# Column sums placed before the last signed products, a shorter VectorE program, and the last mask fetched in three pieces

## The chip, the cores and the metric

One core of a Trainium2 chip runs the kernel. The metric is the device time in microseconds (us) of one execution; lower is better. Five engines work side by side: TensorE (PE in the profile, its weight loads PEld), VectorE (DVE), ScalarE (ACT), GpSimd (POOL) and SyncE (SP), which here only issues transfers. Transfers run on the core's 16 DMA engines.

## What is computed

```python
# x (32,32,512), coeff (32), condition (32), mask (32,512,512) int32, W (512,512), b (512), weights (16,32,32)
output = einsum('bsi,oi->bso', x, W) + b
sign = 2 * mask - 1
diff = einsum('bsi,bio->bso', x, sign)
x = x + output + diff * coeff[:, None, None]
Wc = weights[condition]                      # (32, 32, 32)
x = x + einsum('bct,bcd->bdt', x, Wc)
```

## The kernel before, in words

There are B = 32 batches of S = 32 rows with D = 512 columns. The masks are int32, 1 MB for each batch, 32 MB in all. Everything else that is read comes to some 3 MB, and 2 MB are written. Four batches make a group (BG = 4, G = 8 groups).

For a batch b, VectorE turns the mask (`raw`) into `sgn` = 2c·mask − c in the function `convert` (L280), which takes column slices 0 to 3 of 512 each. TensorE adds four products of x with W and the identity (`linear`, L352) and four products of x with `sgn` (`signed`, L357) in one PSUM bank of `acc`. Each of the four uses its own 32 columns of the array. ScalarE copies the bank to `x1` (`evacuate`, L224). After the four batches of a group TensorE forms the column sums of the small weights, which scale the bias (`gat`, L382), and then four products with the gathered small weights (`second`, L362), three of which end with one increment of `mix_done` and the fourth with another. VectorE's `finish` (L284) adds the bias and writes `y`. The last group is finished and stored in two parts: 96 partitions (batches 28 to 30) and 32 partitions (batch 31).

Every engine has its own program, and semaphores order them. SyncE issues W, both halves of x, then the masks in order into eight slots. From mask 8 on it waits before each issue until TensorE has finished with the slot (`acc_done`). The stores stand behind all masks in its program. The last mask comes as two halves (L150), on `half_landed`. Near the end ScalarE helps VectorE: it converts slice 3 of mask 30 and slice 1 of mask 31 (`convert_slice`, L228). GpSimd prepares `x_now` (L194) and `w2_now` (L200) for each group, which TensorE awaits on `staged`.

The head, before the loop over groups, transposes W and x on TensorE (L312, L321), forms the per-batch factors `twice_c` and `minus_c` on VectorE (L259, L260), adds the identity to W (L265), broadcasts the bias (L340), and gathers the small weights (L344), which VectorE transposes into `w2` in two steps (L273). The small weights come by a DMA of ScalarE's queue (L209) that waits until VectorE has cleared the tile (`cw`, L244).

## Time and profile before

| What | us |
|---|---|
| Time, median of 3 runs (lowest to highest) | 99.87 (99.68 to 100.23) |
| The profiled execution's own time | 99.79 |
| Its span, from first to last instruction | 97.9 |
| TensorE busy | 85.3 |
| VectorE busy | 55.4 |
| ScalarE busy | 25.5 |
| GpSimd busy | 20.9 |

The span is read from the trace; some 1.9 us of the execution's time lie outside it. A group of rows names a line of the kernel, the engine, the tile written and the tiles read; names that hold digits are shown without them (`x` stands for `x1`, `w` for `w2`). The idle time of an engine ahead of a group is in brackets, with what ended it.

### The profile page before, as it was taken

What the parts mean: (1) busy time and instruction counts of PE and PEld (TensorE: products, weight loads), DVE (VectorE), ACT (ScalarE), POOL (GpSimd) and SP (SyncE); (2) the same over time, 40 slices, a digit from 0 to 9 for tenths busy, and PEclk for the clock granted to TensorE, in tenths of its full rate; (3) what the DMA queues carried; (4) which work ended last, traced back from release to release, by engine and by line L of the source; (5) the groups of instructions that cost most, each with busy time, mean ns of one, the idle gap of its engine ahead of it and who ended that gap; (6) DMA issues with size and microseconds to landing.
All of it is one profiled execution on the core that took longest, in us unless ns stands there. A gap on an engine that the chain in (4) does not pass through costs nothing.

```text
span 97.9 us, 1561 instructions
## 1 busy us (share of the span) xinstructions
PE 85.3 (87%) x648; PEld 35.8 (37%) x648; DVE 55.4 (57%) x54; ACT 25.5 (26%) x39; POOL 20.9 (21%) x27
## 2 busy tenths in 40 slices
PE   0069999985999999999999999999979987999850
PEld 0068983102224353453435245344214411432200
DVE  3020825089952990895297377566558555856350
ACT  0500184001322242132224304222321222229310
POOL 6921020009502500600250061025002500000000
PEclk9999999859999999999999999999999999999998
DMA  2999999999999999999999999999999999999963
GB/s 34 388 416 425 425 422 415 419 422 422 425 425 422 425 419 415 422 419 429 425 419 422 422 422 419 419 429 425 425 412 425 422 412 425 425 412 396 404 232 111
DMA packets 6391, 38.88 MB, mean 397 GB/s; under 512 B 741, under 2 KB 741, under 8 KB 2038
## 3 DMA queue, kind: packets, MB, share of 16 engines
q1 hardware_dynamic: 6352, 38.80, 96.4%
q10 hardware_dynamic: 38, 0.07, 0.2%
q14 instruction: 1, 0.01, 0.0%
HBM read 36.77 MB, written 2.10 MB: 397 GB/s over the span
## 4 chain that ended last, share of the span: by engine, by line
PE 48%; DMA 38%; DVE 9%; issue 2%; SPq 0%
DMA raw<-in_mask_Bx4096x_ik_dram 33%; PE acc L357 16%; PE acc L352 14%; DMA x<-in_L_cond_W_dram 5%; PE mix L362 5%; PE acc L312 4%; PE mix L344 4%; DVE sgn L280 3%; DVE wT L265 2%; PE acc L321 2%; DVE y L284 2%; PE gat L382 1%; PE gat L340 1%; DVE w L273 1%; PE gat L317 1%
## 5 line engine op out<-in xcount | busy, mean ns | idle before, releaser
L280 DVE TENSOR_SCALAR sgn<-raw,twice_c,minus_c 128x2048 f32<-128x2048 int32 (+3 forms) x33 | 41.8, 1300 | 10.8 <-DMA raw<-in_mask_Bx4096x_ik_dram 10.8
L357 PE MATMUL acc<-sgn,x_now 128*32 128x512 f32 x256 | 39.9, 596 | 3.2 <-DVE sgn L280 3.1
L352 PE MATMUL acc<-wT,x_now 128*32 128x512 f32 x256 | 42.1, 608 | 0.0
L224 ACT ACTIVATE x<-acc 128x512 f32<-128x512 f32 x32 | 19.1, 597 | 54.8 <-PE acc L357 54.8
L357 PEld LDWEIGHTS acc<-sgn,x_now 128*32 128x32 f32 x256 | 10.4, 109 | 22.8 <-DVE sgn L280 14.6
L352 PEld LDWEIGHTS acc<-wT,x_now 128*32 128x32 f32 x256 | 12.2, 111 | 16.8 <-issue 14.6
L194 POOL COPY x_now<-xT 128x512 f32<-128x512 f32 x8 | 5.9, 739 | 44.6 <-PE mix L362 38.7
L284 DVE SCALAR_TENSOR_TENSOR y<-bias_all,gat,mix 128x512 f32<-128x512 f32 (+2 forms) x9 | 6.8, 754 | 14.9 <-PE mix L362 14.8
L362 PE MATMUL mix<-x,w_now 128*32 128x512 f32 x64 | 12.1, 605 | 0.0
L200 POOL COPY w_now<-w 128x128 f32<-128x128 f32 x8 | 10.2, 1270 | 8.4 <-DVE w L273 7.3
L312 PE MATMUL acc<-ident,x 128*128 128x128 f32 x16 | 3.7, 420 | 5.7 <-DMA x<-in_L_cond_W_dram 5.7
L312 PEld LDWEIGHTS acc<-ident,x 128*128 128x128 f32 x16 | 3.3, 224 | 5.7 <-issue 5.7
L382 PEld LDWEIGHTS gat<-ones,w_now 32*128 32x128 f32 x16 | 2.3, 182 | 6.7 <-issue 6.7
L273 DVE STREAM_TRANSPOSE w<-mix 128x512 f32<-128x512 f32 x2 | 1.9, 1030 | 3.4 <-PE mix L344 3.4
L344 PE MATMUL mix<-x,onehot 128*128 128x512 f32 x4 | 3.7, 1054 | 0.0
L362 PEld LDWEIGHTS mix<-x,w_now 128*32 128x32 f32 x64 | 2.3, 108 | 2.6 <-ACT x L224 2.5
L213 ACT ACTIVATE xT<-mix 128x1024 f32<-128x1024 f32 x1 | 1.0, 1027 | 8.1 <-PE mix L321 8.1
L382 PE MATMUL gat<-ones,w_now 32*128 32x1 f32 x16 | 3.0, 256 | 0.0
L246 DVE TENSOR_SCALAR wrap<-cond_row 1x32 f32<-1x32 int32 x1 | 0.2, 170 | 4.7 <-DMA bias_row<-in_L_cond_b_dram 4.7
L269 DVE COPY xT<-acc 128x1024 f32<-128x1024 f32 x1 | 1.2, 1224 | 2.4 <-PE acc L321 2.4
L265 DVE TENSOR_TENSOR wT<-acc,sgn 128x1024 f32<-128x1024 f32 x2 | 2.3, 1214 | 0.0
L321 PE MATMUL acc<-ident,sgn 128*128 128x128 f32 x16 | 2.2, 289 | 0.2 <-DVE wT L265 0.2
(32 smaller groups left out, 24.0 us busy)
## 6 DMA issues: line engine op xcount, KB each, us to landing
raw<-in_mask_Bx4096x_ik_dram SPq DMA_DIRECT2D x31, 1024.0 KB, 14.2
sgn<-in_x_dram SPq DMA_DIRECT2D x2, 1024.0 KB, 8.3
out_dram<-y SPq DMA_DIRECT2D x7, 256.0 KB, 17.2
x<-in_L_cond_W_dram SPq DMA_DIRECT2D x1, 1024.0 KB, 4.9
raw<-in_mask_Bx4096x_ik_dram SPq DMA_DIRECT2D x2, 512.0 KB, 16.6
out_dram<-y SPq DMA_DIRECT2D x1, 192.0 KB, 2.1
x<-in_L_cond_weights_dram ACTq DMA_DIRECT2D x1, 64.0 KB, 5.9
out_dram<-y SPq DMA_DIRECT2D x1, 64.0 KB, 2.0
```

The lines of the kernel that those rows point to most:

```text
L194: nc.gpsimd.tensor_copy(x_now[:, g % 2, :, :], xT[:, :, P * g:P * g + P]).then_inc(staged, BG // 2)
L200: nc.gpsimd.tensor_copy(w2_now[:, g % 2, :].rearrange("p (b d) -> p b d", b=BG), w2[:, BG * g:BG * g + BG, :]).then_inc(staged, BG // 2)
L224: return nc.scalar.activation(x1[:, b % SLOTS, :], acc[:, b % BG, :], ACT.Copy)
L265: nc.vector.tensor_tensor(wT[:, t:t + 2, :], acc[:, t:t + 2, :], ones_w.rearrange("p (t o) -> p t o", t=T)[:, t:t + 2, :], ALU.add)\
L280: return nc.vector.tensor_scalar(sgn[:, b % SLOTS, lo:hi], raw[:, b % SLOTS, lo:hi], twice_c[:, b:b + 1], minus_c[:, b:b + 1], ALU.mult, A ...
L284: nc.vector.scalar_tensor_tensor(y[p0:p1, g, :], bias_all[p0:p1, :], gat[p0:p1, g % 2, 0:1], mix[p0:p1, g % 2, :], ALU.mult, ALU.add).then ...
L312: last = nc.tensor.transpose(acc[:, t, :].rearrange("p (a q) -> p q a", q=T)[:, q, :], w_in[:, q, :].rearrange("p (a t) -> p t a", t=T)[:, ...
L344: last = nc.tensor.matmul(mix[:, n, :], onehot[:, :, :].rearrange("n t b -> n (t b)"), cw.rearrange("n (c d) -> n d c", c=C)[:, n * NCOND: ...
L352: nc.tensor.matmul(acc[S * t:S * t + S, j, :], x_now[:, g, t, S * j:S * j + S], wT[:, t, :], start=True, stop=False)
L357: last = nc.tensor.matmul(acc[S * t:S * t + S, j, :], x_now[:, g, t, S * j:S * j + S], sgn[:, BG * g + j, D * t:D * t + D], start=False, s ...
L362: return nc.tensor.matmul(mix[S * j:S * j + S, g, :], w2_now[:, g, C * j:C * j + C], x1[:, BG * g + j, :], start=True, stop=True)
L382: nc.tensor.matmul(gat[:, g, 0:1], w2_now[0:C, g, :], ones[0:C, 0:1], start=True, stop=True)
```

## The change

It has these parts.

- **Column sums.** In the loop of TensorE, the column sums of a group stand before the signed products of the group's last batch, not behind them. The waits on `x1_ready` before the third batch's signed products are gone, and one stands before the last batch's.
- **Last masks.** The last mask comes in three pieces: slices 0 and 1, slice 2, slice 3. VectorE converts the first and the third piece, ScalarE the second. ScalarE no longer converts a slice of mask 30, so that VectorE converts all of it.
- **VectorE's program.** The clearing of the small weights' tile moves to GpSimd. `twice_c` and `minus_c` come from one operation with a table of factors, which GpSimd fills. The copy of a part of x from PSUM moves to ScalarE. The transposition of the gathered weights becomes one operation and stands behind the third mask's conversion. Waits for two semaphores in one place are removed. The program as built is 71 instructions of 64 bytes long before and 64 after, with the barriers at its ends. The second `finish` of the last group is the 65th instruction before and the 58th after. SyncE, ScalarE and GpSimd have 61, 57 and 62 instructions before, and 62, 57 and 58 after; TensorE has 438 and 440.
- **GpSimd.** The identity for W is built in `y`, not in `sgn`; TensorE's first transposition now waits for it; the small weights' tile is cleared behind it; `x_now` of a group waits for `y_ready` instead of `mix_done`.

```diff
-            for n in range(2):
-                lo = 2 * D * n
-                sp.dma_start(raw[:, SLOTS - 1, lo:lo + 2 * D], mask_v[B - 1, :, lo:lo + 2 * D])\
-                    .then_inc(half_landed[n], 16)
+            for n, (t0, t1) in enumerate(PIECES):
+                lo, hi = D * t0, D * t1
+                sp.dma_start(raw[:, SLOTS - 1, lo:hi], mask_v[B - 1, :, lo:hi]).then_inc(piece_landed[n], 16)
...
+            for n, factor in enumerate([2.0, -1.0]):
+                nc.gpsimd.memset(factors[:, n, :], factor)
...
+            nc.gpsimd.memset(cw, 0.0).then_inc(cw_zero, 1)
...
-                    pool.wait_ge(mix_done, 2 * g - 2)
+                    pool.wait_ge(y_ready, g - 1)
...
-            nc.vector.memset(cw, 0.0).then_inc(cw_zero, 1)
...
+            nc.vector.tensor_tensor(coeffs[:, :, :], gat[:, 1, B:2 * B].unsqueeze(1).to_broadcast([P, 2, B]),
+                                    factors[:, :, :], ALU.mult).then_inc(coeff_ready, 1)
...
-            dve.wait_ge(xtr_done, 2 * T)
-            nc.vector.tensor_copy(xT[:, 2:T, D:2 * D], acc[:, 2:T, :]).then_inc(xT_dve, 1)
```

On VectorE the head looks like this before: the copy of x, two transpositions, and only then the first masks.

```order
6 L259 TENSOR_SCALAR twice_c<-gat 128x32
7 L260 TENSOR_SCALAR minus_c<-gat 128x32
8 L265 TENSOR_TENSOR wT<-acc,sgn 128x1024 [waits wT_done,ones_w_ready]
9 L265 TENSOR_TENSOR wT<-acc,sgn 128x1024 [waits wT_done]
10 L269 COPY xT<-acc 128x2x512 [waits xtr_done]
11 L273 STREAM_TRANSPOSE w2<-mix 128x16x32 [waits gather_done] x2
12 L280 TENSOR_SCALAR sgn<-raw,twice_c,minus_c 128x2048 [waits mask_landed0,coeff_ready]
```

And so after:

```order
5 L250 TENSOR_TENSOR coeffs<-gat,factors 128x64
6 L255 TENSOR_TENSOR wT<-acc,y 128x1024 [waits wT_done]
7 L255 TENSOR_TENSOR wT<-acc,y 128x1024 [waits coeff_ready]
8 L262 TENSOR_SCALAR sgn<-raw,coeffs 128x2048 [waits mask_landed0]
9 L262 TENSOR_SCALAR sgn<-raw,coeffs 128x2048 [waits mask_landed1]
10 L262 TENSOR_SCALAR sgn<-raw,coeffs 128x2048 [waits mask_landed2]
11 L275 STREAM_TRANSPOSE w2<-mix 128x32x32 [waits gather_done]
```

Three conversions now stand before the transposition, which waits for TensorE's gather.

On TensorE, the end of a group before, with what each row waits for:

```order
51 L379 REGISTER_ALU [waits x1_ready]
52 L357 MATMUL acc<-sgn,x_now 32x512 [waits signs]
53 L357 MATMUL acc<-sgn,x_now 32x512 x3
54 L382 MATMUL gat<-ones,w_now 128x1 [waits staged]
55 L362 MATMUL mix<-x,w_now 32x512 [waits x1_ready]
56 L362 MATMUL mix<-x,w_now 32x512 x2
57 L362 MATMUL mix<-x,w_now 32x512 [waits x1_ready]
```

The same place after:

```order
52 L363 MATMUL gat<-ones,w_now 128x1 [waits staged]
53 L341 MATMUL acc<-sgn,x_now 32x512 [waits signs,x1_ready]
54 L341 MATMUL acc<-sgn,x_now 32x512 x3
55 L346 MATMUL mix<-x,w_now 32x512 [waits x1_ready]
56 L346 MATMUL mix<-x,w_now 32x512 x2
57 L346 MATMUL mix<-x,w_now 32x512 [waits x1_ready]
```

The column sums have changed places with the four signed products, and nothing stands between these and the second products any more.

On VectorE, the end of the program before:

```order
49 L280 TENSOR_SCALAR sgn<-raw,twice_c,minus_c 128x1536 [waits mask_landed6]
50 L280 TENSOR_SCALAR sgn<-raw,twice_c,minus_c 128x512 [waits half_landed0]
51 L280 TENSOR_SCALAR sgn<-raw,twice_c,minus_c 128x1024 [waits half_landed1]
52 L284 SCALAR_TENSOR_TENSOR y<-bias_all,gat,mix 96x512 [waits mix_done]
53 L284 SCALAR_TENSOR_TENSOR y<-bias_all,gat,mix 32x512 [waits mix_done]
```

and after:

```order
46 L262 TENSOR_SCALAR sgn<-raw,coeffs 128x2048 [waits mask_landed6]
47 L262 TENSOR_SCALAR sgn<-raw,coeffs 128x1024 [waits piece_landed0]
48 L262 TENSOR_SCALAR sgn<-raw,coeffs 128x512 [waits piece_landed2]
49 L266 SCALAR_TENSOR_TENSOR y<-bias_all,gat,mix 96x512 [waits mix_done]
50 L266 SCALAR_TENSOR_TENSOR y<-bias_all,gat,mix 32x512 [waits mix_done]
```

The conversion of mask 30 grows from 1536 columns to 2048, and the one behind the last landing shrinks from 1024 to 512.

## Rows read from the trace of the kernel before

**Rows 1.** Page, part 2: 40 slices; DMA busy tenths, then GB/s.
```profile
DMA  2999999999999999999999999999999999999963
GB/s 34 388 416 425 425 422 415 419 422 422 425 425 422 425 419 415 422 419 429 425 419 422 422 422 419 419 429 425 425 412 425 422 412 425 425 412 396 404 232 111
```

**Rows 2.** Chain that ended last, from 90 us: start, us, what.
```profile
73.56 17.04 DMA raw<-in_mask_Bx4096x_ik_dram
...
90.62 0.82 DVE sgn L280
...
91.49 1.06 PE acc L357 x8
92.56 0.31 PE gat L382 x2
92.87 1.02 PE mix L362 x6
...
93.91 0.75 DVE y L284
```

**Rows 3.** Timeline, 88 to 95.5 us: start, us, engine, line, operation, [idle <-releaser].
```profile
88.10 1.08 DVE L280 TENSOR_SCALAR sgn<-raw,twice_c,minus_c 128x1536 f32<-128x1536 int32 x1 [1.15 <-DMA raw<-in_mask_Bx4096x_ik_dram]
...
89.23 1.07 PE L357 MATMUL acc<-sgn,x_now 128*32 128x512 f32 x8
89.38 0.82 ACT L228 ACTIVATE sgn<-raw,minus_c,twice_c 128x512 f32<-128x512 int32 x1
89.38 0.55 DVE L280 TENSOR_SCALAR sgn<-raw,twice_c,minus_c 128x512 f32<-128x512 int32 x1 [0.20 <-DMA raw<-in_mask_Bx4096x_ik_dram]
...
90.12 1.04 PE L352 MATMUL acc<-wT,x_now 128*32 128x512 f32 x8
...
91.49 1.06 PE L357 MATMUL acc<-sgn,x_now 128*32 128x512 f32 x8 [0.33 <-DVE sgn L280]
...
92.49 0.38 PE L382 MATMUL gat<-ones,w_now 32*128 32x1 f32 x2
92.62 0.60 ACT L224 ACTIVATE x<-acc 128x512 f32<-128x512 f32 x1 [1.66 <-PE acc L357]
...
92.80 1.52 PE L362 MATMUL mix<-x,w_now 128*32 128x512 f32 x8
93.27 0.14 PEld L362 LDWEIGHTS mix<-x,w_now 128*32 128x32 f32 x2 [0.33 <-ACT x L224]
...
94.69 0.77 DVE L284 SCALAR_TENSOR_TENSOR y<-bias_all,gat,mix 32x512 f32<-32x512 f32 x1
95.49 0.32 SPq L159 DMA_DIRECT2D out_dram<-y  x1
```

**Rows 4.** Conversion of a full mask late in the run, timeline of VectorE.
```profile
85.61 1.35 DVE L280 TENSOR_SCALAR sgn<-raw,twice_c,minus_c 128x2048 f32<-128x2048 int32 x1
```

**Rows 5.** DMA queues in the stretch 95.66 to 95.68 us.
```profile
q14 instruction: 1, 0.01, 202.5%
```

**Rows 6.** Stretches: length, five engines' busy us, PEclk, DMA share, GB/s.
```profile
96.30:96.80 0.50, 0.00 (x0) 0.00 (x0) 0.00 (x0) 0.00 (x0) 0.00 (x0) 1.00 0.57 156
96.81:96.96 0.15, 0.00 (x0) 0.00 (x0) 0.00 (x0) 0.00 (x0) 0.00 (x0) 1.00 0.00 0
96.96:97.15 0.19, 0.00 (x0) 0.00 (x0) 0.00 (x0) 0.00 (x0) 0.00 (x0) 0.91 0.06 22
```

**Rows 7.** DMA packets in the stretch 96.96 to 97.15 us.
```profile
DMA packets 3, 0.00 MB, mean 22 GB/s; under 512 B 1, under 2 KB 1, under 8 KB 3
```

**Rows 8.** Stretches, columns as in rows 6.
```profile
5.00:88.00 83.00, 79.35 (x609) 34.53 (x613) 50.50 (x48) 20.91 (x33) 16.82 (x18) 0.98 1.01 421
88.20:90.05 1.85, 1.77 (x17) 0.33 (x13) 1.53 (x2) 1.85 (x3) 0.00 (x0) 1.00 1.02 404
90.60:93.00 2.40, 2.07 (x21) 0.60 (x16) 0.81 (x1) 0.74 (x2) 0.00 (x0) 1.00 1.05 405
```

**Rows 9.** Timeline of the head, 0 to 26 us.
```profile
1.96 0.56 ACTq L209 DMA_DIRECT2D x<-in_L_cond_weights_dram  x1
...
1.64 1.80 POOL L174 MEMSET sgn<- 128x2048 f32 x1
...
3.59 1.91 POOL L177 TENSOR_SCALAR_AFFINE_SELECT sgn<-sgn 128x2048 f32<-128x2048 f32 x1
5.72 3.29 PEld L312 LDWEIGHTS acc<-ident,x 128*128 128x128 f32 x16 [5.72 <-issue]
...
7.90 0.35 POOL L182 TENSOR_SCALAR x<-x 128x32 f32<-128x32 f32 x1 [2.40 <-DMA x<-in_L_cond_weights_dram]
...
16.18 3.69 PE L344 MATMUL mix<-x,onehot 128*128 128x512 f32 x4
...
23.00 1.07 PE L357 MATMUL acc<-sgn,x_now 128*32 128x512 f32 x8 [1.27 <-DVE sgn L280]
```

**Rows 10.** DMA issues: out, in, count, KB each, us to landing (median).
```profile
raw<-in_mask_Bx4096x_ik_dram SPq DMA_DIRECT2D x31, 1024.0 KB, 14.2
...
x<-in_L_cond_weights_dram ACTq DMA_DIRECT2D x1, 64.0 KB, 5.9
...
out_dram<-y SPq DMA_DIRECT2D x1, 64.0 KB, 2.0
```

**Rows 11.** The masks' issues (L146): from issue to landing.
```profile
DMA to landing us min/median/max: 9.2/14.2/24.8
```

More of the change, by code:

```diff
@@ L42, in cond_resid_kernel @@
     LAST = G - 1
+    PIECES = [(0, 2), (2, 3), (3, 4)]
     GAP = P // NCOND
@@ L373, in _ @@
                     pe.wait_ge(staged, turn + (first + BG // 2))
-                    for j in range(BG):
+                    for j in range(BG - 1):
                         linear(g, j)
-                        if j >= 2:
-                            pe.wait_ge(x1_ready, turn + (first + j - 1))
                         pe.wait_ge(signs, turn + (first + j + 1))
                         signed(g, j)
+                    linear(g, BG - 1)
                     pe.wait_ge(staged, turn + (first + BG))
                     nc.tensor.matmul(gat[:, g, 0:1], w2_now[0:C, g, :], ones[0:C, 0:1], start=True, stop=True)
+                    pe.wait_ge(x1_ready, turn + (first + 2))
+                    pe.wait_ge(signs, turn + (first + BG))
+                    signed(g, BG - 1)
                     pe.wait_ge(x1_ready, turn + (first + BG - 1))
```

77 lines of the change are left out of this document (30 added, 47 removed).

## The prediction, made before the result was known

> **What bounds the kernel now.** First the slices of the span: the DMA engines are full from the second slice to the 38th, at 400 to 429 GB/s, save two slices near both ends [rows 1]. So the masks' stream sets when the last mask is there, and the middle of the run has no say in the end as long as this stream never runs dry. Then the chain that ended last: from 90.62 us on it no longer holds the stream but a serial tail: conversion, signed products, column sums, second products, two finishes [rows 2]. Then the timeline of that tail [rows 3], which shows how close its parts lie to others: TensorE sits idle only 0.33 us before the last signed products, and ScalarE's evacuation ends just before the last second product. Last the transfers behind the last finish [rows 5 to 7]. The tail from 90.62 to the span's end at 97.9 is 7.3 us; only there can this change move the time, unless it breaks the stream at the head.
>
> **The tail on TensorE.** Mask 30 is now converted by VectorE alone. A full conversion takes 1.35 us late in the run [rows 4] and the 1536 columns took 1.08 [rows 3], so its signed products start 0.27 later: 89.23 + 0.27 = 89.50. Their start to that of the next linear products was 90.12 − 89.23 = 0.89, so linear products of mask 31 start at 90.39. Now come the column sums. Before, they started 1.00 behind the start of the four products ahead (92.49 − 91.49), and what followed started 0.31 later still (92.80) [rows 3]. Placed behind the linear products they give 90.39 + 1.00 + 0.31 = 91.70 as the earliest start of the last signed products.
>
> Is the data there by then? The last piece lands when the last half did. Its conversion of 512 columns takes 0.55 instead of 0.81 [rows 3], which gives 90.62 + 0.55 + 0.05 = 91.22. The smaller pieces cost little: with halves and stores of small packets the stream ran at 404 and 405 GB/s, against 421 with whole masks [rows 8], so 0.5 MB more in the smaller form costs 0.05 us at most: 91.27. The DMA: Bandwidth & Descriptors page of the Trainium skill (section Specifications) puts the smallest transfer for full rate at 512 B; by it this term is zero, and the sum stays as it is. ScalarE's slice lands 0.25 MB earlier, some 0.6 us before the last, and takes 0.82 [rows 3]: 90.0 + 0.8 = 90.8. It then evacuates mask 30 up to 91.4, before the second products ask for it. So the last signed products start at 91.70 and not at 91.49: TensorE's order, no longer the landing, ends last there.
>
> Behind them nothing stands before the second products. These start 0.88 later, at 92.58, instead of 92.80: 0.22 earlier. The first finish was 93.91 − 92.80 = 1.11 behind their start, so it runs 93.69 to 94.44. But the fourth second product waits for ScalarE: the evacuation started 1.13 behind the start of the signed products (92.62) and the product 0.65 behind that (93.27) [rows 3]. Now 92.83 and 93.48. Before, the products ended 1.52 behind 92.80, at 94.32, which is 1.05 behind 93.27; now 94.53, and the second finish starts at 94.58, where it started at 94.69. **Term one: 0.11 us gained.** The column sums leave the tail (0.31), but 0.20 of it comes back by way of the late start. Bounds: if the column sums follow linear products at the spacing of ordinary products (0.89 instead of 1.00), the last signed products start at 91.59 and the term is 0.22; if the switch of shape costs another 0.11, it is zero. I take the middle, since both spacings are read from the same shapes.
>
> **The instruction packet.** At 95.67 the trace has one packet of the instruction queue, 8 KB (0.01 MB in the row); its share of that stretch (202.5% of 0.02 us on 16 engines) makes 0.65 us on one DMA engine [rows 5]. It comes 0.98 us behind the start of the second finish (94.69) [rows 3], which is VectorE's 65th instruction, so I read it as VectorE's program passing its 64th. It falls in front of the last two stores. The last store is 64 KB, two 2 KB packets on each engine. The stretches show that everything else has gone by 96.81, then nothing moves for 0.15 us, and then two packets and the small one that signals the end follow by 97.14 [rows 6, 7]. One engine, held up by 8 KB of code, ends the kernel. The others' signals are in by some 96.80. With 64 instructions VectorE's last one is the wait in the closing barrier, and it can't pass it before the stores are done; SyncE, ScalarE and GpSimd, with 57 to 62, show no such packet in the span. **Term two: 97.14 − 96.80 = 0.34 us gained**, bounded by 0 (the packet stays) and by some 0.4 (the scatter of the other engines' ends).
>
> The Trainium skill speaks against this term: its page Runtime: NRT & Kernel Launch, section Instruction fetch mechanics, says that instruction memory is refilled in blocks of 16 KiB, 256 instructions. By it neither 71 nor 64 reaches a boundary, the packet is not VectorE's, and the sum is term one alone. The packet in the row is 8 KB and comes at the 65th instruction, which is why I hold to the row.
>
> **The head.** VectorE starts on the masks before the gather instead of behind the transposition, so the first signed products need not wait until 23.00 but can follow the first linear ones, near 16.18 + 3.69 + 0.86 = 20.7 [rows 9]: 2.3 us earlier. TensorE then catches up with the stream earlier and waits for masks instead: the stream was full already [rows 1], so this is worth zero. The added waits: TensorE's first transposition waits for the identity for W, which ended at 5.50 and now has two small fills ahead of it, against 5.72, when W is there [rows 9]: 0 to 0.1 us, hidden by the same stream. The clearing of the small weights' tile is now on GpSimd behind it, 0.9 us (half of the 1.80 for twice the columns), so ScalarE's DMA leaves at some 6.6 instead of 1.96. ScalarE's table load queues behind that wait, but its first copy comes 5 us later. With the same 5.9 us to landing [rows 10] and 0.35 for the identity, the gather's operand is ready at 12.9, before 16.18. The copy of x on ScalarE and the one transposition (two of 1.0 each before) hide in the head or beside the stream in the same way. GpSimd's `x_now` now waits for a finish, 0.75 us more in a group that leaves it a whole group's time: nothing.
>
> **Sum.** Against the profiled execution, 99.79: 0.11 + 0.34 = 0.45, to 99.34, its span to 97.4. The median of the runs is 99.87, 0.08 above; so I forecast 99.42 us in the median. A measurement of this kernel can tell about 0.5% from no change, which is 0.5 us: the forecast lies just inside.
>
> **Rivals.**
> 1. The packet stays (another engine's, or VectorE's program still fetches it). For: the rule above, and TensorE's 438 instructions show no packet of their own in the span. Then term one alone: 99.76. Chance 0.2.
> 2. The column sums hide better, or the freed conversions let more of them overlap: term one at 0.22 or above with the packet gone: 99.3 or below. Chance 0.08.
> 3. Slower, by the same packet: the fetch is not gone but moved behind the closing barrier, where nothing hides it. From the second finish's start to the packet's end it took 95.67 + 0.65 − 94.69 = 1.6 us. If VectorE pays that within the 1.9 us outside the span, the time is 99.42 + 1.6 = 101.0; if half of it is hidden beside the others' closing work, 100.2. It decides as soon as VectorE is the last engine through its closing instructions. Against: three engines with 57 to 62 instructions pass the same point behind the barrier already, so the wait would be in the time before. Chance 0.07.
> 4. Slower, at the head: the small weights' DMA, issued behind eight masks, waits for them as masks wait for each other (14.2 median, 24.8 at most) [rows 11]. Eleven 1 MB transfers keep the stream fed until 2.5 + 11.53 MB / 421 GB/s = 29.9, and a transfer takes 2.0 to land [rows 10], so mask 8 must be issued by some 28. First signed products end at 6.6 + L + 0.35 + 3.69 + 0.86 + 1.07 = 12.6 + L. At 14.2 this is 26.8, no loss; from 15.4 on the stream runs dry; at 24.8 it loses 9 us. The nearest row is 5.9, of the same DMA. Chance 0.03.
>
> **How the numbers follow.** The forecast itself has 0.62, from 99.2 to 99.6 with the bounds of both terms and the runs' scatter; 0.27 of it lies below 99.37, beyond the 0.5%. With rival 2 this makes 0.35 for faster by over 0.5%. Slower by over 0.5% has rivals 3 and 4: 0.10. The rest, 0.55, is within 0.5%. The range reaches from 99.1 (the upper bounds of both terms, 0.62, with a little scatter) to 99.9 (rival 1 with no gain from term one), and leaves out the slower rivals.
>
> **What would show it.** In the changed kernel's trace: signed products of mask 31 starting 0.2 later than 91.49 with no wait for VectorE; column sums ahead of them; second products 0.88 behind; the second finish 0.11 earlier against the last landing; no packet of the instruction queue before the last store's end, and the last store landing in 1.7 us instead of 2.0. First signed products near 20.7 with the DMA slices unchanged. I am wrong if the packet is still there, if the last signed products still wait for the landing, or if a DMA slice before the 36th falls below 390 GB/s.

## The result, and the profile after

The changed kernel takes 100.43 us in the median of 20 runs (100.01 to 101.56), the kernel before 100.0 in 20 runs beside them (99.53 to 100.78): a ratio of 1.0054, 95% interval 1.0027 to 1.0080. It is slower by about half a microsecond, and outside the range of the forecast. The profiled execution took 101.06 us, its span 98.2. (Ratios are formed from the single runs without those in a slower state, and not from the medians, so the two can differ, most in experiments 9 and 11.)

The stream is as it was. The page's DMA slices after, which answer to [rows 1]:

```profile
DMA  2999999999999999999999999999999999999961
GB/s 27 400 425 427 404 424 424 420 417 424 424 417 420 420 427 424 427 420 414 427 424 424 414 417 427 427 427 420 417 420 427 420 410 424 424 413 385 408 239 53
```

From the second slice to the 38th only the 37th is below 400, with 385 where the kernel before has 396. The last piece of mask 31 is converted from 90.66 us; before, the last half was from 90.62 [rows 2]. Neither the head nor the smaller pieces moved the end of the stream.

The head, from the timeline (start, us, engine, line, operation, idle time and releaser), which answers to [rows 9]:

```profile
6.54 0.55 ACTq L207 DMA_DIRECT2D x<-in_L_cond_weights_dram  x1
...
11.95 0.35 POOL L184 TENSOR_SCALAR x<-x 128x32 f32<-128x32 f32 x1 [5.44 <-DMA x<-in_L_cond_weights_dram]
...
16.07 3.68 PE L328 MATMUL mix<-x,onehot 128*128 128x512 f32 x4
...
20.57 1.04 PE L341 MATMUL acc<-sgn,x_now 128*32 128x512 f32 x8
```

The small weights' DMA leaves at 6.54 and its identity is added at 11.95, well ahead of the gather at 16.07. TensorE begins the signed products at 20.57, where it began at 23.00.

The tail, from the same view, answering to [rows 3]:

```profile
89.45 1.06 PE L341 MATMUL acc<-sgn,x_now 128*32 128x512 f32 x8 [0.26 <-DVE sgn L262]
...
90.02 0.81 ACT L229 ACTIVATE sgn<-raw,coeffs 128x512 f32<-128x512 int32 x1 [1.04 <-DMA raw<-in_mask_Bx4096x_ik_dram]
90.34 1.04 PE L336 MATMUL acc<-wT,x_now 128*32 128x512 f32 x8
...
90.66 0.55 DVE L262 TENSOR_SCALAR sgn<-raw,coeffs 128x512 f32<-128x512 int32 x1 [0.51 <-DMA raw<-in_mask_Bx4096x_ik_dram]
...
91.31 0.38 PE L363 MATMUL gat<-ones,w_now 32*128 32x1 f32 x2
...
91.62 1.06 PE L341 MATMUL acc<-sgn,x_now 128*32 128x512 f32 x8
...
92.50 1.95 PE L346 MATMUL mix<-x,w_now 128*32 128x512 f32 x8
...
93.59 1.66 DVE L266 SCALAR_TENSOR_TENSOR y<-bias_all,gat,mix 96x512 f32<-96x512 f32 x2 [2.38 <-PE mix L346]
...
95.28 0.33 SPq L160 DMA_DIRECT2D out_dram<-y  x1
```

The column sums stand ahead of the last signed products, these wait for no conversion any more (no releaser in their row), and the last store is issued at 95.28 instead of 95.49: 0.21 us gained. Counted from the start of the last conversion, the store is issued after 4.62 us instead of 4.87, so 0.25 us are gained there. And yet the span ends 0.3 later. What follows the issue, first the DMA queues in the stretch 96.33 to 96.35 us, then two stretches (length, five engines' busy us, PEclk, DMA share, GB/s) and the packets from 96.84 to 97.2:

```profile
q14 instruction: 1, 0.01, 161.2%
```

```profile
96.30:96.55 0.25, 0.00 (x0) 0.00 (x0) 0.00 (x0) 0.00 (x0) 0.00 (x0) 1.00 0.43 115
96.56:96.84 0.28, 0.00 (x0) 0.00 (x0) 0.00 (x0) 0.00 (x0) 0.00 (x0) 1.00 0.00 0
```

```profile
DMA packets 3, 0.00 MB, mean 11 GB/s; under 512 B 1, under 2 KB 1, under 8 KB 3
```

The instruction packet has not gone. It comes at 96.34 instead of 95.67 [rows 5], and takes 161.2% of 0.02 us on 16 engines = 0.52 us. Before, it began 0.18 us behind the last store's issue; now 1.05. Everything else has gone by 96.55, nothing but the instruction packet moves for 0.28 us, and then, where that packet ends, one engine brings its two 2 KB packets and the signal (before: 0.15 us of stillness [rows 6]). The last row of SyncE's waits, before and after (us, times, longest):

```profile
SPq L52 <- DMA out_dram<-y: 1.6, 1, 1.6
```

```profile
SPq L54 <- DMA out_dram<-y: 2.2, 1, 2.2
```

The balance of the two profiled spans, from single records: store issue −0.21; issue to the end of the last data packet 1.66, now 1.91 (+0.25); from there to the span's end 0.71, now 1.04 (+0.34). Together +0.38 us. Over all runs the changed kernel's span has a mean of 98.39, and the kernel before, beside the experiments, 98.0 to 98.3; where both ran side by side on one chip (experiment 13), it is 98.34 against 98.00.

The rest of the loss lies outside the span: 1.74 to 1.99 us in 11 of the 20 runs, 2.55 to 2.96 in the other 9, mean 2.25, against a mean of 1.87 to 1.94 in the kernel before beside the experiments. That is some +0.34 here, but only +0.08 in experiment 13 (1.98 against 1.90). The spans of the 20 runs of the kernel before are not on record, so how the half microsecond divides between the two parts is not settled.

### The profile page after: what moved, and what is told of

It is laid out like the page before. It is cut to its first block, busy times and chain, and to the rows that moved or that the text cites. A ratio compares the mean times of both kernels' runs of the same rounds, so it can differ in the third digit from the quotient of the medians.

```text
span 98.2 us, 1559 instructions
## 1 busy us (share of the span) xinstructions
PE 86.8 (88%) x648; PEld 35.7 (36%) x648; DVE 55.1 (56%) x50; ACT 25.7 (26%) x39; POOL 24.5 (25%) x30
## 4 chain that ended last, share of the span: by engine, by line
PE 68%; DMA 18%; DVE 5%; POOL 5%; issue 1%; POOLq 0%
PE acc L341 23%; PE acc L336 21%; DMA raw<-in_mask_Bx4096x_ik_dram 18%; PE mix L346 10%; PE acc L296 4%; PE mix L328 4%; DVE wT L255 2%; PE acc L305 2%; POOL y L178 2%; PE gat L363 2%; POOL y L176 2%; DVE sgn L262 1%; PE gat L324 1%; DVE y L266 1%; PE gat L301 1%
## 5 line engine op out<-in xcount | busy, mean ns | idle before, releaser
L262 DVE TENSOR_SCALAR sgn<-raw,coeffs 128x2048 f32<-128x2048 int32 (+2 forms) x33 | 43.8, 1346 | 14.7 <-DMA raw<-in_mask_Bx4096x_ik_dram 14.7
L336 PE MATMUL acc<-wT,x_now 128*32 128x512 f32 x256 | 43.8, 594 | 0.0
L195 POOL COPY x_now<-xT 128x512 f32<-128x512 f32 x8 | 10.8, 1347 | 39.0 <-DVE y L266 37.9
L346 PE MATMUL mix<-x,w_now 128*32 128x512 f32 x64 | 15.6, 595 | 0.0
L341 PEld LDWEIGHTS acc<-sgn,x_now 128*32 128x32 f32 x256 | 9.3, 108 | 14.9 <-DVE sgn L262 7.4
L198 POOL COPY w_now<-w 128x128 f32<-128x128 f32 x8 | 8.2, 1024 | 7.8 <-DVE w L275 7.8
L346 PEld LDWEIGHTS mix<-x,w_now 128*32 128x32 f32 x64 | 3.2, 109 | 10.9 <-ACT x L223 6.2
L255 DVE TENSOR_TENSOR wT<-acc,y 128x1024 f32<-128x1024 f32 x2 | 2.3, 1216 | 0.0
L305 PEld LDWEIGHTS acc<-ident,sgn 128*128 128x128 f32 x16 | 2.0, 211 | 0.8 <-issue 0.8
L211 ACT ACTIVATE xT<-acc 128x1024 f32<-128x1024 f32 x2 | 2.0, 1025 | 0.9 <-PE acc L305 0.9
```

The lines of the kernel that those rows point to most:

```text
L195: nc.gpsimd.tensor_copy(x_now[:, g % 2, :, :], xT[:, :, P * g:P * g + P]).then_inc(staged, BG // 2)
L198: nc.gpsimd.tensor_copy(w2_now[:, g % 2, :].rearrange("p (b d) -> p b d", b=BG), w2[:, BG * g:BG * g + BG, :]).then_inc(staged, BG // 2)
L262: return nc.vector.tensor_scalar(sgn[:, b % SLOTS, lo:hi], raw[:, b % SLOTS, lo:hi], twice_c[:, b:b + 1], minus_c[:, b:b + 1], ALU.mult, A ...
L305: last = nc.tensor.transpose(bank.rearrange("p (i r) -> p r i", r=T)[:, r, :], x_in[:, n, D * r:D * r + D].rearrange("p (a t) -> p t a", t ...
L336: nc.tensor.matmul(acc[S * t:S * t + S, j, :], x_now[:, g, t, S * j:S * j + S], wT[:, t, :], start=True, stop=False)
L341: last = nc.tensor.matmul(acc[S * t:S * t + S, j, :], x_now[:, g, t, S * j:S * j + S], sgn[:, BG * g + j, D * t:D * t + D], start=False, s ...
```

## The experiments

"Delay" is the time from the last store's issue to the start of the 8 KB instruction packet, "cost" the time from that issue until SyncE goes on. A delay and a cost are read from one profile each. "Long" are runs with over 2.3 us outside the span; the kernel before has 10 of them in 141 runs. A mean span is that of all runs of an experiment. "Fills" are one-element memsets at the start of VectorE's program, where it waits anyway; each is one instruction more.

**1. Three instructions fewer on VectorE.** The three small operations on the condition's index went to GpSimd.

```diff
+nc.gpsimd.tensor_copy(cond_f[:, :], cond_row[:, :]).then_inc(table_step, 1)
+nc.gpsimd.tensor_scalar(wrap[:, 0:B], cond_f[:, :], 0.0, float(NCOND), ALU.is_lt, ALU.mult)
...
-dve.wait_ge(small_landed, 48)
-nc.vector.tensor_scalar(wrap[:, 0:B], cond_row[:, :], 0.0, float(NCOND), ALU.is_lt, ALU.mult)
```

> The changed kernel with VectorE's three small operations on the conditions (1 partition, 32 elements) moved to GpSimd, which does them in four; VectorE's program has 61 instructions instead of 64, GpSimd's 62, the tail is untouched. Theory A (the code packet is VectorE's: it asks for it when it comes to the last of 64 instructions, and the packet holds up the last store): no packet of the instruction queue before the last store has landed; the last store takes some 1.6 us from issue to the end of its packets instead of 1.9; span 97.5 to 97.7 instead of 98.2 to 98.6, time 0.6 us below the changed kernel, ratio to the kernel before 0.995 to 1.000. Rival B (another engine's packet, or one that comes with the end of any program): the packet is still at 96.3, span 98.2 to 98.6, ratio 1.003 to 1.008. Also open: in 9 of 19 runs of the changed kernel 2.5 to 2.9 us lie outside the span, in the others 1.7 to 2.0. If the packet causes this too, all runs are at 1.7 to 2.0 here.

Measured: 100.82 us, 1.0081 (1.0041 to 1.0120), mean span 98.29, 5 of 8 long. The packet is still there, at 96.86 with a delay of 1.34, and the cost is 2.70. A second profile of the changed kernel, in experiment 13, has nearly the same (a delay of 1.36, a cost of 2.75), so this run doesn't show that the packet comes later with 61 instructions than with 64. It shows that a shorter program doesn't remove it. The issue and the queue's row (stretch 96.855 to 96.875):

```profile
95.52 0.32 SPq L161 DMA_DIRECT2D out_dram<-y  x1
```

```profile
q14 instruction: 1, 0.01, 106.9%
```

**2. and 3. Many more: 80 on the changed kernel, 83 on the kernel before.**

```diff
+for n in range(16):
+    nc.vector.memset(spare[:, n:n + 1], 0.0)
 dve.wait_ge(small_landed, 48)
```

(and `range(12)` in the kernel before)

> The changed kernel with 16 tiny fills (1 element each) at the start of VectorE's program, where it waits for the first transfers anyway: 80 instructions instead of 64, so that the 64th is a conversion near 65 us. Theory A: the packet comes there, in the middle of the masks' stream, and not at the end; the last store is free; span 97.5 to 97.7, ratio 0.995 to 1.000. Rival B: the packet stays at 96.3 and the span at 98.2 to 98.6, ratio 1.003 to 1.008.

> The kernel before with 12 such fills at the start of VectorE's program: 83 instructions instead of 71. Theory A: the packet, at 95.67 in the kernel before, moves some 10 us or more ahead; the last store ends 0.3 us earlier, span 97.5, ratio 0.995 to 0.998. Rival B: the packet stays near 95.7, the span at 97.9, ratio 1.000 within 0.002.

Measured: 100.28, 1.0036 (1.0003 to 1.0070), mean span 98.03, 6 of 12 long; and 99.93, 0.9994 (0.9961 to 1.0027), mean span 98.08, none long. In both the packet now falls in mid-stream, at 60.13 and 52.18, and the last store costs 1.62 and 1.66 only: so it was the packet that made it 1.99 and 2.58. But the last data came later. Experiment 3, timeline:

```profile
91.30 0.81 DVE L283 TENSOR_SCALAR sgn<-raw,twice_c,minus_c 128x1024 f32<-128x1024 int32 x1 [0.69 <-DMA raw<-in_mask_Bx4096x_ik_dram]
```

That was 90.62 before [rows 2], and the store's issue is at 96.16 instead of 95.49. One engine of the sixteen stays behind from the packet on until the last mask. Each mask's landing is signalled by the sixteen engines one by one, and in experiment 3 the last of these signals comes 0.01 to 0.06 us behind the one before it in every mask up to 50.7 us, and 0.70 to 0.77 us behind it in every mask from 53.9 on; in experiment 2 the step is from 0.01 to 0.81. What the end gained, the stream gave back.

**4. The column sums put back**, all else as changed.

```diff
-pe.wait_ge(staged, turn + (first + BG))
-nc.tensor.matmul(gat[:, g, 0:1], w2_now[0:C, g, :], ones[0:C, 0:1], start=True, stop=True)
 ...
 signed(g, BG - 1)
+pe.wait_ge(staged, turn + (first + BG))
+nc.tensor.matmul(gat[:, g, 0:1], w2_now[0:C, g, :], ones[0:C, 0:1], start=True, stop=True)
```

> The changed kernel with the column sums behind the last signed products of a group again; all else, VectorE's 64 instructions too, is as changed. By the row of the changed kernel (second store issued at 95.28, against 95.49 before) the new place of the sums is a gain: here the last signed products start at 91.3 instead of 91.6, the second products 0.1 later, both stores 0.1 later, time 0.1 us (0.001) above the changed kernel. The packet stays behind the second finish in either theory. If the column sums' place were what made the changed kernel slower, this one would be 0.4 us faster than it, at a ratio of 1.000 to the kernel before.

Measured: 99.73, 1.0005 (0.9969 to 1.0041), mean span 97.88, 4 of 12 long. The issue is at 95.35, delay 0.85, cost 2.22. Without the step that was to shorten the tail, the span is shorter by 0.3 us in the profiles and by 0.5 in the means. The issue is 0.07 later than in the changed kernel, but so is the last landing, by 0.09 (conversion from 90.75 instead of 90.66): counted from the last conversion's start it takes 4.60 us here and 4.62 there. The new place of the column sums gains nothing at the issue, and with it the packet is later by 0.2 and the cost higher by 0.36.

**5. and 6. Seven and ten fills** on the changed kernel, which makes VectorE's program 71, as before, and 74.

```diff
+for n in range(7):
+    nc.vector.memset(spare[:, n:n + 1], 0.0)
 dve.wait_ge(small_landed, 48)
```

> The changed kernel with 7 tiny fills at the start of VectorE's program: 71 instructions, as before the change, with the second finish of the last group as the 65th. All else as changed. Theory C (the code packet's place against the last two stores makes the span: in the middle of the stream it makes one DMA engine lag for the rest, at 95.67 it costs 0.34 us, behind 96.2 it costs 0.6 us and more): the packet comes some 1.0 us behind the start of the second finish, near 95.5, with the first of the two stores; span 97.6 to 97.8, 0.6 below the changed kernel. Rival D (the order of the column sums itself costs the 0.5 us of span between e4 and the changed kernel): the packet's place changes nothing, span 98.2 to 98.6.

> The same with 10 fills: 74 instructions, the first finish of the last group near the 65th place. Theory C: the packet comes near 94.6 to 94.9, behind the long queue of stores and before the last two, where all DMA engines are idle; it costs nothing, span 97.3 to 97.5, the lowest of all. Or, if it falls ahead of the last mask's landing, the lag of one engine brings the span to 98. Rival D: 98.2 to 98.6.

Measured: 99.81, 0.9981 (0.9946 to 1.0016), mean span 97.85; and 99.70, 0.9986 (0.9955 to 1.0017), mean span 97.90; 3 of 12 long each. Seven useless instructions go with a mean span 0.5 us shorter, also against experiment 7 beside them on the same chip (98.37). The issue hardly moves (95.32 against 95.28), the delay is 0.71 and the cost 2.12. In experiment 6 I had expected the packet near 94.6 to 94.9, ahead of the last two stores; it came at 96.16, with a delay of 0.79 and a cost of 2.15. The shorter program is thus the other thing that made the packet late.

**7. and 8. The mask's pieces.** The changed kernel with two pieces, which takes one instruction from SyncE; the kernel before with its second half in two transfers, which adds one.

```diff
-PIECES = [(0, 2), (2, 3), (3, 4)]
+PIECES = [(0, 2), (2, 4)]
```

```diff
-for n in range(2):
+for t0, t1, n in [(0, 2, 0), (2, 3, 1), (3, 4, 1)]:
```

> The changed kernel with the last mask in two pieces again (slices 0 and 1, slices 2 and 3), ScalarE's slice and VectorE's slice both behind the second piece; SyncE's program is 61 instructions long instead of 62. ScalarE's conversion of 0.81 us then ends at 91.5, just ahead of the column sums' end at 91.6, so the tail moves by less than 0.1. Theory E (the 0.9 us that lie outside the span in 24 of 52 runs of the changed kernel and its variants, but in 2 of 43 of the kernel before and its variant, come with SyncE's 62nd instruction): all runs have 1.7 to 2.1 us outside the span. Rival F (they come with something else of the change): 2.5 to 2.9 in about half of the runs.

> The kernel before, with the second half of the last mask issued as two transfers of one slice each, awaited together: SyncE's program has 62 instructions instead of 61, all else is as before. Theory E: in about half of the runs 2.5 to 2.9 us lie outside the span. Rival F: nearly none, and the span within 0.1 us of 98.0; the time within 0.1 us of the kernel before.

Measured: 100.33, 1.0034 (1.0002 to 1.0065), mean span 98.37, 3 of 12 long; and 100.11, 1.0009 (0.9983 to 1.0035), mean span 98.20, 1 of 12 long. Pieces and SyncE's count change nothing in the span: the theory that the long part outside came from SyncE's 62nd instruction fell.

**9. to 11. One half of the change alone.** Experiment 9 is the kernel before with only the tail of the change (three pieces, whole conversion of mask 30 on VectorE, column sums ahead); 10 is the changed kernel with the tail of before; 11 is 9 with three fills.

```diff
-                    for j in range(BG):
+                    for j in range(BG - 1):
                         linear(g, j)
...
+                    linear(g, BG - 1)
                     pe.wait_ge(staged, turn + (first + BG))
                     nc.tensor.matmul(gat[:, g, 0:1], w2_now[0:C, g, :], ones[0:C, 0:1], start=True, stop=True)
+                    pe.wait_ge(x1_ready, turn + (first + 2))
+                    pe.wait_ge(signs, turn + (first + BG))
+                    signed(g, BG - 1)
```

> The kernel before with the tail of the change alone: column sums ahead of the last signed products, the last mask in three pieces with one slice on ScalarE, mask 30 wholly on VectorE. The head, GpSimd's work and VectorE's 71 instructions are those of before. Theory C (the packet's place makes the span): packet near 95.5 to 96.0 as in e5, stores 0.2 us ahead of the kernel before, span 0.2 to 0.4 below it. Theory G (the 0.9 us outside the span in 33 of 88 runs of the changed kernel and its variants come with the head part of the change): here 0 to 1 runs in 12 have more than 2.3 us outside; time 0.3 us below the kernel before, ratio 0.996 to 0.998. If they come with the tail: about 4 in 12, ratio 1.000.

> The changed kernel with the tail of before: column sums behind, two halves, ScalarE's two slices. The head, GpSimd's work and VectorE's 64 instructions are those of the change. Theory C: the packet comes some 0.9 to 1.0 us behind the drain at the end of VectorE's program, near 96.2 to 96.4, against a second store issued at 95.5: its cost rises from 0.35 to about 0.6, span 0.1 to 0.3 above the kernel before. Theory G: 4 to 5 of 12 runs with more than 2.3 us outside, so ratio 1.003 to 1.006. If the outside part comes with the tail: none, ratio 1.002.

> The tail part alone as in e9, with 3 tiny fills at VectorE's start: 74 instructions. By the series so far (a longer program reaches its closing drain sooner: 1.11 us behind the second finish's start at 61 instructions, 0.97 at 64, 0.64 at 71, 0.50 at 74) the packet comes no later than in e9; what it costs between the second store's issue and SyncE's release stays at 0.35 to 0.6 us. Span within 0.1 us of e9. If the closing drain alone decided when the packet comes, it would come 0.15 us earlier than in e9 and the span fall by 0.1.

Measured: the tail alone 101.43, 1.0098 (1.0062 to 1.0134), mean span 99.27, 4 of 12 long; the head alone 100.03, 1.0019 (0.9984 to 1.0054), mean span 98.08, 3 of 12 long; experiment 11 101.79, 1.0057 (1.0006 to 1.0107), none long. The profile of experiment 9, with a span of 99.6, is like most of its runs; that of 11 is the longest of its runs, 101.2, and its times are not compared with others. What I had expected of 9 failed by a microsecond, and this shows what the forecast had missed. The chain that ended last in experiment 9 (start, us, what):

```profile
29.73 0.31 PE gat L373 x2
30.04 1.00 PE acc L350 x8
31.04 1.33 PE mix L355 x7
...
38.81 0.31 PE gat L373 x2
39.12 0.99 PE acc L350 x8
```

and the same stretch of the kernel before:

```profile
29.21 0.31 PE gat L382 x2
29.52 1.03 PE mix L362 x7
...
37.84 0.31 PE gat L382 x2
```

From column sums to column sums a group of four samples takes 38.81 − 29.73 = 9.08 us with the new order, and 37.84 − 29.21 = 8.63 with the old. The reason stands in the waits of TensorE's loads for the second products, first of the kernel before, then of the changed one, then of experiment 9 (total, times, longest):

```profile
PEld mix L362 <- ACT x L224: 2.5, 8, 0.3
```

```profile
PEld mix L346 <- ACT x L223: 6.2, 8, 0.8
```

```profile
PEld mix L355 <- ACT x L224: 6.2, 8, 0.8
```

ScalarE's evacuation used to lie beside the column sums; now nothing lies between the last signed products and the second product that needs it, so TensorE waits 0.8 instead of 0.3 us, in each of the eight groups. In experiment 9 TensorE starts the signed products at 22.69 us and never catches up with the stream; the chain is TensorE's to the very end. The changed kernel has the same 9.08 us for a group (column sums at 25.90 and at 34.98), but there the head, 2.4 us earlier, pays for it: the chain is TensorE's up to 70.68 and the stream's from then on (in the second profile, experiment 13, from 52.35):

```profile
70.68 17.35 DMA raw<-in_mask_Bx4096x_ik_dram
...
91.38 0.31 PE gat L363 x2
91.69 0.99 PE acc L341 x8
92.68 1.78 PE mix L346 x8
94.48 0.77 DVE y L266
```

In the kernel before, the chain was the stream's from 55.07 on:

```profile
55.07 15.57 DMA raw<-in_mask_Bx4096x_ik_dram
```

So the head gives TensorE the lead that the eight times 0.45 us use up. But the order alone doesn't make experiment 9 slow. In its profile the granted clock is at the lower level, 0.50, from 23 to 26 us, and the first signed and the next linear products take 1.93 and 1.91 us instead of 1.06 and 1.04, so that the second signed products start 3.41 us behind the first ones instead of 1.72: another 1.7 us of lag. Two of its twelve runs have a mean granted clock of 1.0, and both have a span of 98.2, like the changed kernel; one at 0.983 has 98.2 too, and the other nine, at 0.976 to 0.983, have 99.3 to 99.9. In experiment 11 the three runs at 1.0 have 98.2 to 98.4, the nine at 0.973 to 0.983 have 99.3 to 101.2. So the microsecond is seen only where the low clock comes on top of the new order and the head of before; no run sets the clock apart from the rest. What a still later head does at nearly full clock stands in experiment 14.

**12. Both repairs**: column sums back and seven fills, on the changed kernel (the edits of 4 and 5 together).

> The changed kernel with both repairs: column sums behind the last signed products again (as e4) and 7 tiny fills at VectorE's start, 71 instructions (as e5). From the traces so far the packet's delay behind the second store's issue is 0.18 us in the kernel before, 0.71 in e5, 0.85 in e4 and e10, 1.05 in the changed kernel, and SyncE's release behind that issue takes 1.99, 2.12, 2.22, 2.21, 2.58 us. If both parts add (theory C as it now stands), the delay here is 0.2 to 0.5, the release 2.0 to 2.1 us behind an issue at 95.35: span 97.6 to 97.8, 0.1 below e4 on its chip and 0.3 to 0.5 below the kernel before on this one; ratio 0.995 to 0.999, the part outside the span as in the other variants. If only one of the two parts matters, or if they don't add, span as e4 and e5: 97.9. TensorE's groups should take 8.6 us each here and in the kernel before, against 9.07 in e9.

Measured: 99.85, 0.9976 (0.9950 to 1.0003), none of 12 long, mean span 97.87 against 98.15 for the kernel before on that chip. The packet is back at 95.51 with a delay of 0.18 and a cost of 2.04. Against the changed kernel's first profile, with its 1.05, the order taken back alone had lowered the delay by 0.20 and the program's length alone by 0.34; both together lower it by 0.87, more than the sum. In the mean span both together give no more than either alone (97.87 against 97.88 and 97.85). By the ratios this version is 0.6 to 0.8% faster than the changed kernel, and it is not shown to be faster than the kernel before, since the interval holds 1.

**13. to 16. The part outside the span.** The trace has records behind the span's end too. Where the profiled execution is long outside, a second instruction packet stands there: 16 KB, on queue 8. The changed kernel's DMA between 99.9 and 101.5 us (the packets, then the queue's row):

```profile
DMA packets 1, 0.02 MB, mean 10 GB/s; under 512 B 0, under 2 KB 0, under 8 KB 0
...
q8 instruction: 1, 0.02, 4.9%
```

It begins at 100.06 and takes 4.9% of 1.6 us on 16 engines, 1.25 us; it ends at 101.30, and the measured time is 101.06. In experiments 3, 9 and 12 it ends at 100.53, 102.45 and 100.13, and the times are 100.29, 102.21 and 99.89: 0.24 us less each time. Experiments 13 to 16 are the changed kernel again, and with the programs of TensorE (31 instructions), ScalarE (8) and GpSimd (8) made longer by waits that are already met.

```diff
+for n in range(64):
+    pe.wait_ge(ones_w_ready, 1)
 pe.wait_ge(w_landed, 16)
```

```diff
+for n in range(16):
+    act.wait_ge(bias_done, 1)
```

```diff
+for n in range(16):
+    pool.wait_ge(cw_landed, 16)
```

> The changed kernel itself once more, as the yardstick for the three runs beside it. What is open is the part of the time that lies outside the span: 1.74 to 1.99 us in 11 of its 20 runs so far, 2.55 to 2.96 us in 9. In the 14 profiles so far, a packet of the instruction queue of 16 KB stands behind the span's end in four, and those four have 2.1 to 2.9 us outside the span; the ten without it have 1.77 to 1.93. In all four the measured time equals the end of that packet less 0.24 us. Theory P: the time ends with this packet wherever it comes. Expected: if the profile shows the packet, outside the span over 2.05 us and the time at the packet's end less 0.24 us within 0.02; if it doesn't, 1.75 to 1.95 us. Rival: the packet is a bystander, and one of the next four profiles breaks the rule. Time 100.2 to 100.6 us, 4 to 7 of 12 runs long outside the span.

> The changed kernel with TensorE's program made 31 instructions longer (waits that are already met, ahead of its first transposition; TensorE waits there anyway). Theory Q: the 16 KB packet is TensorE's, fetched when its program passes a block's end in the closing work; then a program longer by 31 moves that point, and the share of runs with a long part outside the span falls to 0 to 1 of 12, or rises to 11 or 12. Rival: another engine's packet, or chance: 4 to 7 of 12 as in the run beside it. The span stays at 98.2 to 98.7 us by both.

> The changed kernel with ScalarE's program 8 instructions longer (waits already met, ahead of the bias copy). The same question as for TensorE: if the 16 KB packet is ScalarE's, or if it depends on when ScalarE reaches the closing barrier, the share of long parts outside the span goes to 0 to 1 of 12 or to 11 or 12; otherwise 4 to 7 of 12 as in the unchanged one beside it. The span stays at 98.2 to 98.7 us.

> The changed kernel with GpSimd's program 8 instructions longer (waits already met, ahead of the small weights' identity). The same question for GpSimd: 0 to 1 or 11 to 12 of 12 runs long outside the span if its program decides, 4 to 7 of 12 if not. The change itself made GpSimd's program longer by two fills and one clearing, so this is the one that the change touched in that direction. The span stays at 98.2 to 98.7 us.

Measured: the changed kernel again 100.20, 1.0034 (1.0001 to 1.0067), mean span 98.34 (before there: 98.00), 2 of 12 long, so below the 4 to 7 expected; with ScalarE longer 100.11, 1.0051 (1.0017 to 1.0085), 4 of 12 long; with GpSimd longer 100.63, 1.0092 (1.0057 to 1.0127), mean span 98.66, 4 of 12 long; with TensorE longer 102.12, 1.0227 (1.0164 to 1.0290), mean span 100.2, none of 6 long. In the last, the 16 KB packet stands in mid-run, between 23.9 and 25.2 us:

```profile
q8 instruction: 1, 0.02, 5.1%
```

This speaks for queue 8's packet being TensorE's program, and with it gone from the end none of the six runs was long. It rests on one profile: in experiment 11, with TensorE's program as in the changed kernel, the same 16 KB packet stands at 97.72, beside the last store, and in twelve of the other profiles it isn't recorded at all, so its place varies without a change of that program too. The span is 1.8 us longer, which I had not expected: the waits themselves cost time, the first transposition starts at 9.13 instead of 5.71, and the head's lead, needed for the groups, is gone. (Its three runs with a mean granted clock of 0.99 or more have spans of 99.5 to 99.7, the three at 0.98 have 100.8.) From the timeline:

```profile
9.13 3.38 PE L297 MATMUL acc<-ident,x 128*128 128x128 f32 x16 [9.13 <-issue]
```

With eight more instructions, in experiments 15 and 16, ScalarE and GpSimd each fetch a packet of 8 KB of their own, at 94.39 (queue's row of 94.39 to 94.41) and at 80.36, besides VectorE's at 96.26 and 96.59:

```profile
q14 instruction: 1, 0.01, 96.6%
```

GpSimd's falls into the stream, and the mean span is 0.3 us longer. In these two profiles VectorE's packet has a delay of 1.02 and 1.04 and the cost is 2.53 and 2.50; in experiment 14 it is 1.35 with 2.72. No profile of the 18 breaks the rule: the four with the 16 KB packet behind the span have 2.10 to 2.83 us outside it, the other fourteen 1.78 to 1.96.

## Why the prediction was wrong

**Term one, the tail on TensorE: right in its times, too small, and not by the step I gave it to.** Last signed products forecast at 91.70, measured 91.62, with no wait for VectorE; second products 92.58, measured 92.50; first finish 93.69, measured 93.59; second finish 94.58, measured 94.48. All 0.08 to 0.10 early; the gain at the store's issue is 0.21 instead of 0.11, against the last landing 0.25. Of the 0.08, 0.05 came because the linear products began at 90.34 and not at 90.39, and 0.03 because the column sums followed by 0.97 and not by 1.00; the bound of 0.89 was not reached. But the gain isn't the order's: with the column sums back in their old place (experiments 4 and 12) the store is issued 4.60 us behind the start of the last conversion, with the new order 4.62. It comes from that conversion, 0.55 us instead of 0.81. I had put that into the sum only as a condition that no longer decides.

**The new order in the other groups: missed.** I worked out the order's effect for the last group alone. It costs TensorE 0.45 us in each group, 3.6 in all, shown by the waits and by the group times of the changed kernel and of experiment 9. The step that failed is "the middle of the run has no say in the end": it has one where the new order meets the head of before and the low clock (experiments 9 and 11), and where it meets a later head (experiment 14). The changed kernel escapes this with its head earlier by 2.4 us, and I had priced that head at zero. Experiment 4's shorter span doesn't come from there: the changed kernel's last piece lands no later than before.

**Term two, the instruction packet: the step that failed.** "With 64 instructions VectorE's last one is the wait in the closing barrier, and it can't pass it before the stores are done": it does not need to pass. The packet came at 61, 64, 71 and 74 instructions alike, only at other times. Instead of 0.34 us gained, the cost of the last store rose from 1.99 to 2.58. The profiles, all but that of experiment 11, sort themselves by two things, the length of VectorE's program and the place of the column sums. The last column is the mean span against that of the kernel before beside it; it is left out where something else lengthened the run.

| Profiles | VectorE's instructions | Column sums | Delay, us | Cost, us | Mean span, us |
|---|---|---|---|---|---|
| before, 8, 12 | 71 | behind | 0.18 | 1.99, 2.23, 2.04 | −0.08 (8), −0.28 (12) |
| 4, 10 | 64 | behind | 0.85 | 2.22, 2.21 | −0.22, −0.06 |
| 5, 6, 9 | 71, 74, 71 | ahead | 0.71, 0.79, 0.70 | 2.12, 2.15, 2.07 | −0.43, −0.38 (5, 6) |
| after, 7, 13, 15, 16, 14 | 64 | ahead | 1.02 to 1.36 | 2.50 to 2.75 | +0.09 (7), +0.34 (13), +0.25 (15) |
| 1 | 61 | ahead | 1.34 | 2.70 | +0.19 |

Experiments 2 and 3, with the packet in mid-stream, have 1.62 and 1.66. The changed kernel itself has 1.05 with 2.58 and, in experiment 13, 1.36 with 2.75, so a single delay is good to some 0.3 us. The first row stands clear of the others by more than that; between the middle rows and the last two the firmer evidence is the cost (2.07 to 2.22 against 2.50 to 2.75) and the mean spans. Each of the two repairs by itself makes the last store cheap again. Why the place of the column sums has a say in when VectorE's packet comes is not shown. The Trainium skill's page Runtime: NRT & Kernel Launch (section Instruction fetch mechanics) speaks of blocks of 16 KiB, 256 instructions, and calls the cost of a crossing mostly hidden. The packet on queue 8 is of that size. For the other engines it is half, as the 8 KB rows say; and here neither kind was hidden.

**The rivals.** Rival 1 had the packet stay at its place and cost nothing more. Rival 3 had it move to a place where nothing hides it, and this is nearest to what happened; but it moved into the store, not behind the barrier, and I gave it 0.07. What I held against it, that three other engines pass the same point without harm, was no evidence, since a packet hurts by the DMA engine that it holds up and not by the engine that fetches it.

**The head: right in its times.** The operand forecast at 12.9 was there at 12.3, first signed products forecast near 20.7 came at 20.57, the stream is undisturbed; experiment 10 puts the head alone at 1.0019 with 1 in its interval.

**The part outside the span: not thought of.** I took 1.9 us for a constant. In the changed kernel it is a mixture, and its long value is the end of the 16 KB packet. Counting experiment 13, 11 of 32 runs are long against 10 in 141. That the measured time ends with the packet where there is one is shown (four profiles, 0.24 us each); that the packet is TensorE's rests on experiment 14. Why it comes in some runs and not in others, and why oftener after the change, stays open: the new order makes TensorE's program two instructions longer, but experiments 4 and 10 have a program of the old length and 4 and 3 long in 12. The bound of 2.3 us also hides some cases: experiments 3 and 12 have none above it, but three runs each at 2.05 to 2.3, and both their profiles, with 2.10 and 2.15, have the packet. Above 2.05 us there are 11 in 32 against 17 in 141.

Two more things stay open. Which instruction sets off VectorE's packet was not found: it stands near the end of the run with 74 and at 60 us with 80. And from the last data packet's end to the span's end it takes 1.04 to 1.05 us in all twelve profiles with a delay of 0.7 us or more (that of experiment 11 aside), but 0.71 to 0.73 in four where the packet came at 0.18 or in mid-stream, and 0.83 in experiment 8. This step of 0.3 us makes up more than half of what term two lost. It lies ahead of SyncE's going on, that is in the signal of the last DMA engine: SyncE goes on 0.67 us behind the last packet in the twelve and 0.34 to 0.36 in the four, and from there to the span's end it is 0.37 us in each of the 18. Why that signal takes longer no record names.

## What to carry to other kernels

An order that shortens the last group must be priced in every group: look at what the moved work was hiding, here ScalarE's evacuation beside the column sums. And a kernel that ends in a small store has the instruction packets in its balance: find them in the trace (kind "instruction"), note when they fall relative to the last store and to the stream, and try a few idle instructions more or fewer before you count on one being gone. Price a gain by taking back one part at a time, counted from the last landing: the part that was meant to gain here, the new order, gained nothing. A difference that lies outside the span is worth a look at the records behind the span's end.

## What the runs showed of the hardware

- A program longer by 7 instructions made the kernel faster (experiment 5 against 7, on one chip: mean span 97.85 against 98.37; the changed kernel itself has 98.39). One shorter by 3 still had the packet (experiment 1).
- A packet of 8 KB in mid-stream took 0.33 us on one of sixteen DMA engines, and the last mask's data came 0.7 to 0.85 us later, 30 to 40 us on (experiments 2 and 3); that engine's signals stayed 0.70 to 0.82 us behind the others' all the way. In experiment 16 GpSimd's packet, 0.31 us at 80.36, left 0.43. A full stream of big transfers didn't even it out.
- The column sums' change of tile shape shows in the spacing: signed products that follow linear ones start 0.86 us behind them, those that follow column sums take 1.00 to the next. The Trainium skill's page TensorEngine Tiling (Array Packing), section Key Properties, says that a change of tiling mode drains the engine; the rows agree, at 0.14 us each.
- The granted clock fell to half, its 1.2 GHz level, between 18 and 22 us in the kernel before, although TensorE had been busy without a gap since 13 us. Linear products that took 1.04 us elsewhere took 1.94 there. In the changed kernel's profile no slice is below 90% of full speed, and the mean is 1.0; in experiment 9 the low stretch came later, from 23 us on, where it cost 1.7 us of lag (see there). Stretches of the kernel before (columns as above):

```profile
19.00:20.00 1.00, 1.00 (x6) 0.20 (x8) 0.10 (x1) 0.00 (x0) 0.00 (x0) 0.50 1.00 418
20.00:21.00 1.00, 1.00 (x8) 0.00 (x0) 1.00 (x2) 0.00 (x0) 0.00 (x0) 0.50 0.97 401
```

and the page's clock row of the changed kernel (9 is 90% or more):

```profile
PEclk9999999999999999999999999999999999999999
```
